# Sharing the queries' layout between VectorE and ScalarE at a group's seam, with the first segment ahead of y's rest columns

## The chip, the cores and the metric

The kernel runs on one core of a Trainium2 chip. The metric is the time on the device in microseconds (us), the median of several executions. The engines named here are TensorE (PE in the profile, its weight loads PEld), VectorE (DVE), ScalarE (ACT), GpSimd (POOL) and SyncE (SP), whose queue issues the transfers between memories.

## What is computed

A small vision tower over 64 images of 96x96x3: 36 tokens an image, a token embedding, one attention block and one feed-forward block, each on layer-normalised tokens and added to its input. The part that matters here is the attention (T = 36 tokens, C = 256, H = 16 heads, L = 72 latent columns):

```python
Wdkv = x @ latent_w + latent_b
q = jnp.einsum('btc,hcl->bhtl', x, Wd_w) + Wd_b[None, :, None, :]
scores = jnp.einsum('bhtl,bsl->bhts', q, Wdkv) / sqrt(d_head)
scores = jnp.where(causal, scores, -jnp.inf)
attn = jax.nn.softmax(scores, axis=-1)
y = jnp.einsum('bhts,bsl->bhtl', attn, Wdkv)
z = jnp.transpose(y, (0, 2, 1, 3)).reshape(b, t, h * 72)
return z @ out_w + out_b
```

Keys and values are the same latent columns. The kernel splits each float32 operand into a float16 high and a float16 low part and adds three products.

## The kernel before

The 64 images are eight groups (GROUPS) of eight images (G), 288 token columns a group (GT). Every engine runs the same software pipeline: `pipeline` calls a prologue and then `step(g)` for g = 0 to 9. In step g the scores of group g are turned to shares of the softmax, the values of group g-1 are multiplied, the output product of group g-2 is made, and the queries of group g+1 are made and laid out. `early(g, n)` is g < n. Each engine's order is written out by hand; engines meet only through counting semaphores.

The end of a step is called a seam here: seam g stands at the end of step g, and there the queries of group g+1 become ready for their scores. Queries take this way:

1. TensorE makes ten chunks (nine of queries, one of keys) in `q_chunk` (L634); ScalarE keeps the high part (`q_high`, L807, and L812 for the keys), VectorE the low part (`q_low`, L922, L925).
2. SP moves each chunk from `qp` to `qT`, with the 72 latent columns on the partitions (`move_q`, L582). Every transfer adds 16 to `q_moved`.
3. VectorE lays `qT` out for the scores (`tile_q`). The 36 tokens of an image are four segments of eight tokens (NJ = 4) and four rest tokens. A segment is two copies of 72x1024 into `qt` (L936: high and low part), the rest columns are two copies of 72x512 into `qt_rest` (L940). After each segment VectorE adds one to `q_segments`, after the rest one to `q_tiled`.
4. TensorE makes 108 small score products (`score`, L659): 24 a segment and 12 for the rest. It waits once ahead of each segment. From step 2 to 6 the scores stand between the products of `out_first` (L712): nine products first, then six scores after each of the eighteen others. At the end of the prologue and of steps 0 and 1 they stand alone.

Beside it runs y, the result of the values. For each image TensorE writes y to a PSUM bank, ScalarE keeps the high part (`y_high`, L829), VectorE the low part (`y_low`, L1004). The rest tokens of all eight images come last in the step: `y_high_rest` (L833) and `y_low_rest` (L1009), which adds one to `y_rest_lo`. On that SP waits in `move_z`, which then issues nine transfers from y to `z` (L592). The next step needs them twice: ScalarE's first copy of y waits for all nine before it writes y again (`act.wait_ge(z_moved, 16 * LC * g)` in `y_high`), and TensorE waits for them ahead of its first output product (`out_second`).

VectorE's order at a seam is the low part of the keys (L925), `y_low_rest` (L1009), `tile_q` (L936, L940), then the low part of the shares (L1048), and at the start of the next step the mask (`add_mask`, L951), which waits for the scores. ScalarE's is keys (L812), `y_high_rest` (L833), v (L895), then `out_keep` twice (L865), which empties the output product's banks.

Of the kernel before, what the change touches and what calls it, by code (L numbers as in the profile page):

```python
# [25 lines left out]
TOK = GRID * GRID  # L26
# [34 lines left out]
def vit_tower(nc, x, consts, tok_w, lat_w, lat_b, wd_w, wd_b, out_w, out_b, w_gate, w_up, w_down, out):  # L61
# [3 lines left out]
    with ExitStack() as whole:  # L65
# [381 lines left out]
        with ExitStack() as two:  # L447
# [43 lines left out]
            q_lo = sem("q_lo")  # L491
            q_moved = sem("q_moved")
            q_segments = sem("q_segments")
            q_tiled = sem("q_tiled")
            scores = sem("scores")
            masked = sem("masked")
            top_done = sem("top_done")
# [23 lines left out]

            Y_BANKS = (6, 2)
            Q_BANKS = (0, 3)
            SCORES = 3 * (NJ * G + PAIRS)
            LEAD = 3 * LC - SCORES // 6

# [36 lines left out]
            def y_rest(part):  # L563
                return y[:, :, part, :].rearrange("p h (i t) -> p h i t", i=G)[:, :, :, NJ * T8:TOK]

            def seg(t, n):
                off, m, w, _ = SEGS[n]
                return t[:, off:off + m * w].rearrange("p (m w) -> p m w", w=w)
# [5 lines left out]
            @block.sync  # L574
            def _(sp):
                def move_q(g):
                    for c in range(LC):
                        sp.wait_ge(q_lo, QN * g + c + 1)
                        if not early(g, 1) and c == 0:
                            sp.wait_ge(q_tiled, g)  # L580

                        sp.dma_start(qT[c:c + 7 * LC + 1:LC, :, :, :].rearrange("l h s t -> l h (s t)"),  # L582
                                     qp[:, c, :, :].rearrange("p s t -> p (s t)")).then_inc(q_moved, 16)

                def move_z(g):
                    if g == 0:
                        sp.wait_ge(ow_split, 3)
                    if g >= 2:
                        sp.wait_ge(out_psum, 2 * (g - 1))
                    sp.wait_ge(y_rest_lo, g + 1)  # L590
                    for c in range(LC):
                        sp.dma_start(z[:, g % 2, c, :, :].rearrange("p s t -> p (s t)"),  # L592
                                     y[c:c + 7 * LC + 1:LC, :, :, :].rearrange("l h s t -> l h (s t)")).then_inc(z_moved, 16)

                def step(g, has_scores, has_values, has_out, has_q):
                    if has_q:
                        move_q(g + 1)
                    if early(g, GROUPS) and not has_q:
                        load_ffn()
                    if has_values:  # L600
                        move_z(g - 1)

                def load_ffn():
                    sp.wait_ge(q_tiled, GROUPS)
                    sp.wait_ge(scores, GROUPS)
                    for n, w in enumerate((w_gate, w_up)):
                        sp.dma_start(ffn[n].rearrange("p (n c) -> p n c", n=NI), w.rearrange("(n p) c -> p n c", p=P)).then_inc(ffn_in, 16)
                    sp.dma_start(ffn[2].rearrange("p (m i) -> p m i", m=KC),
                                 w_down.rearrange("(m p) i -> p m i", p=P)).then_inc(ffn_in, 16)

                pipeline(sp, step, lambda: move_q(0))

            @block.tensor
            def _(pe):
# [24 lines left out]
                def score(g, k):  # L639

                    n, i, part = k // (3 * G), k // 3 % G, k % 3
                    if k == 0:
                        pe.wait_ge(q_lo, QN * (g + 1))
                        if not early(g, 1):
                            pe.wait_ge(masked, g)
                        if not early(g, 2):
                            pe.wait_ge(y_lo, G * (g - 1))
                    if k % (3 * G) == 0:
                        pe.wait_ge(*((q_segments, NJ * g + n + 1) if n < NJ else (q_tiled, g + 1)))
                    qq, kk = ((0, 0), (0, 1), (1, 0))[part]  # L650
                    if n < NJ:
                        w = SEGS[n][2]
                        bank, col = ((3, 0), (3, 64), (2, 0), (2, 192))[n]
                        dst = ps[:, bank, col + i * w:col + (i + 1) * w]
                        rows, keys = qt[:, qq, n, i, :], kst[:, i, 2 * kk, 0:w]
                    else:
                        dst = ps[:, 3, 192 + 2 * TOK * i:192 + 2 * TOK * (i + 1)]
                        rows, keys = qt_rest[:, qq, i, :], kst[:, 2 * i:2 * i + 2, 2 * kk, :]
                    mm = pe.matmul(dst, rows, keys, start=(part == 0), stop=(part == 2))  # L659
                    if k == SCORES - 1:  # L660
                        mm.then_inc(scores, 1)
# [139 lines left out]
            def _(act):  # L801
# [13 lines left out]
                def sum_weights(n):  # L815

                    act.wait_ge(ffn_in, 48)
                    nc.scalar.activation(ternary[n], ffn[n], ACT.Abs, accum_out=sums[:, n:n + 1]).then_inc(sums_act, 1)

                def aT_keep(g, n):  # L820
                    act.wait_ge(turned, 5 * g + n + 1)
                    width = PAIRS * P if n == 0 else 8 * P
                    nc.scalar.copy(aT[:, n, 0:width], ps[0:3 * TOK, 4 + n % 2, :].bitcast(F16)[:, 0:width]).then_inc(aT_act, 1)
# [11 lines left out]
                def step(g, has_scores, has_values, has_out, has_q):  # L835
# [55 lines left out]
                    if has_scores:  # L891
                        act.wait_ge(v_turned, g + 1)
                        if not early(g, 1):
                            act.wait_ge(pv, G * g)
                        nc.scalar.copy(v[:, :, :].rearrange("p i l -> p (i l)"),  # L895
                                       ps[0:3 * TOK, 5, :].bitcast(F16)[:, 0:G * L]).then_inc(v_kept, 1)
                    if at(g, GROUPS):
                        act.wait_ge(mean_steps, 4)
                        for n in range(3):
                            nc.scalar.activation(ffn[n], ffn[n], ACT.Identity, bias=magic[:, 0:1], scale=wscale[:, n:n + 1]).then_inc(w_rounded, 1)  # L900
# [10 lines left out]
                def first():  # L911
                    for c in range(QN):
                        q_high(0, c)

                pipeline(act, step, first)

            @block.vector
            def _(dve):
# [7 lines left out]
                                                 scalar=kbias[:, 0:1], in1=kst[:, :, 0, :].rearrange("p i (r w) -> p i r w", w=GRID),  # L926
                                                 op0=ALU.add, op1=ALU.subtract).then_inc(q_lo, 1)

                def tile_q(g):
                    dve.wait_ge(q_moved, 16 * LC * (g + 1))  # L930
                    if not early(g, 1):
                        dve.wait_ge(scores, g)
                    tokens = [qT[:, :, part, :].rearrange("l h (i t) -> l i h t", i=G) for part in range(2)]
                    for j in range(NJ):
                        for part in range(2):
                            ins = dve.tensor_copy(qt[:, part, j, :, :].rearrange("l i (h t) -> l i h t", h=H),  # L936
                                                  tokens[part][:, :, :, j * T8:(j + 1) * T8])
                        ins.then_inc(q_segments, 1)
                    for part in range(2):
                        ins = dve.tensor_copy(qt_rest[:, part, :, :].rearrange("l m (b h t) -> l (m b) h t", b=2, h=H),  # L940
                                              tokens[part][:, :, :, NJ * T8:TOK])
                    ins.then_inc(q_tiled, 1)

                def add_mask(g):
                    dve.wait_ge(scores, g + 1)
# [65 lines left out]
                def step(g, has_scores, has_values, has_out, has_q):  # L1011
# [12 lines left out]
                    for i in range(G):  # L1024
                        if has_values:
                            y_low(g - 1, i)
                        q(i + 2)
                        if early(g, 1) and i >= G - 3:
                            third = i - (G - 3)
                            part = slice(third * LC // 3, (third + 1) * LC // 3)  # L1030
                            dve.wait_ge(ow_hi_done, third + 1)
                            dve.scalar_tensor_tensor(out=ow_lo[:, part, :], in0=ow[:, part, :], scalar=shrink[:, 2:3], in1=ow_hi[:, part, :],
                                                     op0=ALU.mult, op1=ALU.subtract).then_inc(ow_split, 1)
                        if has_values and i == 1:
                            aT_keep(g - 1, 3)
                        if has_values and i == 3:
                            aT_keep(g - 1, 4)
                        if has_scores and i == 3:
                            totals(g)
                    if has_values:  # L1040
                        y_low_rest(g - 1)
                    if has_q:
                        tile_q(g + 1)
                    if has_scores:
                        dve.wait_ge(share_hi, g + 1)
                        for n in range(NJ + 1):
# [15 lines left out]
                def first():  # L1062
                    for c in range(QN):
                        q_low(0, c)
                    tile_q(0)

                pipeline(dve, step, first)

# [337 lines left out]
```

## Time and profile before

| | us |
|---|---|
| time, median of three runs | 456.12 (454.03 to 456.50) |
| the profiled execution, its time | 454.22 |
| its span | 452.1 |
| busy: TensorE's matmuls | 339.8 |
| busy: VectorE | 319.5 |
| busy: ScalarE | 257.9 |
| busy: GpSimd | 166.9 |
| VectorE's y waits for ScalarE (L1004) | 22.6 idle before it |
| TensorE's scores wait for VectorE's layout (L659) | 18.4 idle before it |
| TensorE's output products wait for z (L712) | 12.2 idle before it |

Between the span and the time of the profiled execution lie 2.1 us. No engine is busy all the time, so what bounds a step is a chain over several engines, and it is read from the waits inside it. Granted clock is the TensorE clock as a share of full speed (2.4 GHz); half of it is 1.2 GHz. Over the span its mean is 0.888.

### The profile page before, as it was taken

How to read it: one execution, taken by the hardware profiler on the slowest of the kernel's cores; microseconds unless marked ns; L12 is line 12 of the kernel's file. 1: busy time of each engine (PE TensorE's matmuls, PEld its weight loads, DVE VectorE, ACT ScalarE, POOL GpSimd, SP SyncE). 2: the span in 40 equal slices, each digit the busy share in tenths (PEclk: the TensorE clock that was granted, in tenths of full speed). 3: DMA queues.
4: the chain of work that ended last, by engine and by line, in shares of the span. 5: the costliest groups of instructions: out<-in, count | busy, mean ns of one | idle time of the engine just before them, and what ended most of it. 6: DMA issues, size and time to landing. Idle time of an engine off the chain costs nothing. (4 is left out here: it accounts for less than half of the span.)

```text
span 452.1 us, 8807 instructions
## 1 busy us (share of the span) xinstructions
PE 339.8 (75%) x3281; PEld 257.3 (57%) x3281; DVE 319.5 (71%) x771; ACT 257.9 (57%) x442; POOL 166.9 (37%) x213
## 2 busy tenths in 40 slices
PE   0799797658497788979797987566493876678684
PEld 0799796345384667768585866354271334444342
DVE  2378967454787885988888787655615699998882
ACT  2365436424647374847657374383722468878885
POOL 1876973401211030111111030300004868888673
PEclk9999989687568698999999899886977589999998
DMA  8944000032213334334242434821300000000011
GB/s 317 310 113 185 1 1 1 25 95 57 60 26 95 124 86 128 99 96 119 84 137 84 124 93 141 279 87 32 117 1 0 0 4 12 32 27 25 23 38 58
DMA packets 33418, 37.71 MB, mean 83 GB/s; under 512 B 7776, under 2 KB 32608, under 8 KB 32864
## 3 DMA queue, kind: packets, MB, share of 16 engines
q1 hardware_dynamic: 33088, 37.05, 26.4%
q8 instruction: 26, 0.43, 0.4%
q10 hardware_dynamic: 288, 0.10, 0.1%
q14 instruction: 16, 0.13, 0.1%
HBM read 13.55 MB, written 2.36 MB: 35 GB/s over the span
## 5 line engine op out<-in xcount | busy, mean ns | idle before, releaser
L712 PE MATMUL ps<-z_memory,ow_hi 128*128 128x288 f16 x288 | 68.9, 301 | 12.2 <-DMA z_memory<-y 12.2
L1077 POOL TENSOR_TENSOR e<-s,top 128x64 f32<-128x64 f32 (+4 forms) x40 | 16.7, 451 | 123.0 <-DVE top L965 123.0
L1004 DVE TENSOR_TENSOR y<-ps,y 72x512 f16<-72x512 f32 x64 | 43.1, 675 | 22.6 <-ACT y L829 22.5
L807 ACT ACTIVATE qp<-ps,qbias 128x288 f16<-128x288 f32 x72 | 36.0, 501 | 36.1 <-PE ps L634 35.9
L829 ACT CAST y<-ps 72x512 f16<-72x512 f32 x64 | 37.0, 579 | 24.4 <-PE ps L698 18.2
L634 PE MATMUL ps<-xnT_hi,wq_hi 128*128 128x288 f16 x144 | 44.8, 311 | 6.0 <-DVE qp L922 3.5
L922 DVE SCALAR_TENSOR_TENSOR qp<-ps,qbias,qp 128x288 f16<-128x288 f32 x72 | 36.6, 510 | 16.7 <-ACT qp L807 16.1
L659 PE MATMUL ps<-kst,qt_memory 72*128 72x8 f16 (+3 forms) x768 | 31.5, 176 | 18.4 <-DVE qt_memory L936 18.4
L634 PE MATMUL ps<-xnT_lo,wq_hi 128*128 128x288 f16 x144 | 44.5, 309 | 0.0
L634 PE MATMUL ps<-xnT_hi,wq_lo 128*128 128x288 f16 x144 | 44.3, 308 | 0.0
L712 PE MATMUL ps<-z_memory,ow_lo 128*128 128x288 f16 x144 | 43.6, 303 | 0.0
L659 PEld LDWEIGHTS ps<-kst,qt_memory 72*128 72x128 f16 x768 | 28.6, 100 | 23.7 <-issue 21.0
L1234 POOL TENSOR_SCALAR xn<-h,mv,rstd 128x256 f32<-128x256 f32 x18 | 22.0, 1224 | 51.4 <-DVE rstd L1348 51.4
L1243 POOL TENSOR_TENSOR square<-relu 128x1024 f32<-128x1024 f32 x18 | 34.1, 1895 | 18.5 <-ACT relu L1274 16.1
L712 PEld LDWEIGHTS ps<-z_memory,ow_hi 128*128 128x128 f16 x288 | 28.8, 102 | 20.4 <-issue 13.9
L227 POOL TENSOR_SCALAR xo<-xr 128x768 f32<-128x768 f32 x17 | 36.3, 2138 | 10.3 <-PE ps L405 10.3
L1084 POOL TENSOR_TENSOR a<-e,rtotal 128x64 f32<-128x64 f32 (+4 forms) x40 | 17.4, 468 | 49.9 <-DVE rtotal L977 49.9
L696 PE MATMUL ps<-aT,v 108*72 108x512 f16 x64 | 26.1, 409 | 12.0 <-DVE y L1004 11.1
L420 PE MATMUL ps<-tokw_hi,xT_hi 128*128 128x256 f32 x108 | 33.2, 308 | 0.0
L1178 PE MATMUL ps<-wuT,xqT 128*128 128x512 bf16 x72 | 19.8, 400 | 17.0 <-DVE act_h L1316 17.0
L420 PE MATMUL ps<-tokw_lo,xT_hi 128*128 128x256 f32 x108 | 31.7, 293 | 0.0
L420 PE MATMUL ps<-tokw_hi,xT_lo 128*128 128x256 f32 x108 | 31.6, 293 | 0.0
(165 smaller groups left out, 910.1 us busy)
## 6 DMA issues: line engine op xcount, KB each, us to landing
qT_memory<-qp SPq DMA_DIRECT2D x72, 144.0 KB
z_memory<-y SPq DMA_DIRECT2D x72, 144.0 KB
xr<-in_x_dram SPq DMA_DIRECT2D x2, 2304.0 KB, 11.7
xr<-in_x_dram SPq DMA_DIRECT2D x2, 1152.0 KB, 8.8
out_dram<-h SPq DMA_DIRECT2D x18, 128.0 KB, 1.7
wd<-in_L_attn_Wd_w_dram SPq DMA_DIRECT2D x2, 576.0 KB
z_memory<-in_L_attn_out_w_dram SPq DMA_DIRECT2D x9, 128.0 KB
qT_memory<-in_L_ffn_w_gate_dram SPq DMA_DIRECT2D x1, 1024.0 KB, 7.5
```

Of the source, the lines that this page charges most:

```text
L227: pool.tensor_scalar(xo[:, u, :].rearrange("p (a r) -> p a r", r=RUN), xr[:, k % 2, :, w, :], 1.0, None, ALU.mult).then_inc(x_ordered, 1)
L420: mm = pe.matmul(ps[:, 4 + u, 0:C], a[:, u, c, :], wt[:, c, :], start=(c == 0 and n == 0), stop=(c == FC - 1 and n == 2))
L634: mm = pe.matmul(ps[0:m, Q_BANKS[c % 2], 0:GT], w, tokens, start=(n == 0), stop=(n == 3 * KC - 1))
L659: mm = pe.matmul(dst, rows, keys, start=(part == 0), stop=(part == 2))
L696: pe.matmul(ps[0:L, Y_BANKS[b], :].rearrange("p (h j t) -> p j h t", j=NJ, t=T8), v[:, i, :], aT[:, n, b * NJ * P:(b + 1) * NJ * P], start ...
L712: mm = pe.matmul(ps[:, m, 0:GT], w[:, c, m * P:(m + 1) * P], z[:, g % 2, c, part, :], start=(n == 0), stop=(n == 3 * LC - 1))
L807: nc.scalar.activation(qp[:, c, 0, :].rearrange("p (r w) -> p r w", w=GRID), by_row(ps[:, Q_BANKS[c % 2], 0:GT]), ACT.Identity, bias=qbias ...
L829: nc.scalar.copy(y[:, :, 0, i * TOK:i * TOK + NJ * T8], y_psum(i)).then_inc(y_hi, 1)
L922: dve.scalar_tensor_tensor(out=qp[:, c, 1, :].rearrange("p (r w) -> p r w", w=GRID), in0=by_row(ps[:, Q_BANKS[c % 2], 0:GT]), scalar=qbias ...
L1004: dve.tensor_tensor(y[:, :, 1, i * TOK:i * TOK + NJ * T8], y_psum(i), y[:, :, 0, i * TOK:i * TOK + NJ * T8], ALU.subtract).then_inc(y_lo, 1)
L1234: pool.tensor_scalar(xn[:, p % 2, i, :], tile_of(2 * p + i), mv[:, p % 2, i, 0:1], rstd[:, p % 2, i:i + 1], ALU.subtract, ALU.mult).then_i ...
L1243: pool.tensor_tensor(square[:, s % 2, :], relu[:, s % 2, :], relu[:, s % 2, :], ALU.mult).then_inc(square_done, 1)
```

## The change

VectorE lays out segments 0 to 2 (DVE_SEGS = 3) and ScalarE segment 3 and the rest columns (ACT_SEGS = 2 semaphore steps). ScalarE's `tile_q` stands behind v and ahead of `out_keep`, and waits for the same transfers. On VectorE the first segment, with the wait for the transfers in front of it, now precedes `y_low_rest`; segments 1 and 2 follow it. TensorE and SP wait on the two counters that replace `q_tiled`. What is computed, the transfers and TensorE's order stay as they were.

```diff
+            DVE_SEGS = NJ - 1
+            ACT_SEGS = NJ + 1 - DVE_SEGS
...
+            def q_segment(part, j):
+
+                tokens = qT[:, :, part, :].rearrange("l h (i t) -> l i h t", i=G)
+                if j < NJ:
+                    return qt[:, part, j, :, :].rearrange("l i (h t) -> l i h t", h=H), tokens[:, :, :, j * T8:(j + 1) * T8]
+                return qt_rest[:, part, :, :].rearrange("l m (b h t) -> l (m b) h t", b=2, h=H), tokens[:, :, :, NJ * T8:TOK]
...
                         if not early(g, 1) and c == 0:
-                            sp.wait_ge(q_tiled, g)
+                            sp.wait_ge(q_segments, DVE_SEGS * g)
+                            sp.wait_ge(q_tiled_act, ACT_SEGS * g)
...
                 def load_ffn():
-                    sp.wait_ge(q_tiled, GROUPS)
+                    sp.wait_ge(q_segments, DVE_SEGS * GROUPS)
+                    sp.wait_ge(q_tiled_act, ACT_SEGS * GROUPS)
...
                     if k % (3 * G) == 0:
-                        pe.wait_ge(*((q_segments, NJ * g + n + 1) if n < NJ else (q_tiled, g + 1)))
+                        pe.wait_ge(*((q_segments, DVE_SEGS * g + n + 1) if n < DVE_SEGS else (q_tiled_act, ACT_SEGS * g + n - DVE_SEGS + 1)))
...
+                def tile_q(g):
+                    act.wait_ge(q_moved, 16 * LC * (g + 1))
+                    if not early(g, 1):
+                        act.wait_ge(scores, g)
+                    for j in range(DVE_SEGS, NJ + 1):
+                        for part in range(2):
+                            ins = nc.scalar.copy(*q_segment(part, j))
+                        ins.then_inc(q_tiled_act, 1)
...
+                    if has_q:
+                        tile_q(g + 1)
...
+                    tile_q(0)
...
+                    if has_q:
+                        tile_q(g + 1, (0,))
                     if has_values:
                         y_low_rest(g - 1)
                     if has_q:
-                        tile_q(g + 1)
+                        tile_q(g + 1, range(1, DVE_SEGS))
...
-                    tile_q(0)
+                    tile_q(0, range(DVE_SEGS))
```

VectorE at seam 1, the first that has both y's rest columns and a layout, in the kernel before: kst is the keys, y the rest columns (72x16x8x4), qt_memory the segments, qt_rest the rest, ap the shares, s the masked scores.

```order
L925 SCALAR_TENSOR_TENSOR kst<-ps,kbias,kst 72x8x36 [waits q_hi]
L1009 TENSOR_TENSOR y<-ps,y 72x16x8x4 [waits y_rest_hi]
L936 COPY qt_memory<-qT_memory 72x1024 [waits scores,q_moved]
L936 COPY qt_memory<-qT_memory 72x1024 x7
L940 COPY qt_rest<-qT_memory 72x512 x2
L1048 TENSOR_TENSOR ap<-a,ap 128x8x8 [waits share_hi]
L1048 TENSOR_TENSOR ap<-a,ap 128x8x16
L1048 TENSOR_TENSOR ap<-a,ap 128x8x24
L1048 TENSOR_TENSOR ap<-a,ap 128x8x32
L1048 TENSOR_TENSOR ap<-a,ap 128x4x36
L951 TENSOR_TENSOR s<-ps,mask 128x64 [waits less_top,scores]
```


The same place in the changed kernel:

```order
L949 SCALAR_TENSOR_TENSOR kst<-ps,kbias,kst 72x8x36 [waits q_hi]
L960 COPY qt_memory<-qT_memory 72x1024 [waits scores,q_moved]
L960 COPY qt_memory<-qT_memory 72x1024
L1028 TENSOR_TENSOR y<-ps,y 72x16x8x4 [waits y_rest_hi]
L960 COPY qt_memory<-qT_memory 72x1024 x4
L1069 TENSOR_TENSOR ap<-a,ap 128x8x8 [waits share_hi]
L1069 TENSOR_TENSOR ap<-a,ap 128x8x16
L1069 TENSOR_TENSOR ap<-a,ap 128x8x24
L1069 TENSOR_TENSOR ap<-a,ap 128x8x32
L1069 TENSOR_TENSOR ap<-a,ap 128x4x36
L970 TENSOR_TENSOR s<-ps,mask 128x64 [waits less_top,scores]
```


The wait for `q_moved` and two copies now stand ahead of y's rest columns, and four copies are gone from behind them.

ScalarE at seam 2, the first with an output product, in the kernel before: y's rest columns, v, the output product's banks (outT), then the next step's first copies.

```order
L833 CAST y<-ps 72x16x8x4 [waits pv]
L895 COPY v<-ps 108x576 [waits pv,v_turned]
L865 ACTIVATE outT<-ps,obias,out_scale 128x6x48 [waits out_psum] x2
L823 COPY aT<-ps 108x512 [waits turned]
L807 ACTIVATE qp<-ps,qbias 128x288 [waits q_moved,q_psum]
L823 COPY aT<-ps 108x1024 [waits turned]
```


The same place in the changed kernel:

```order
L854 CAST y<-ps 72x16x8x4 [waits pv]
L916 COPY v<-ps 108x576 [waits pv,v_turned]
L838 COPY qt_memory<-qT_memory 72x1024 [waits scores,q_moved]
L838 COPY qt_memory<-qT_memory 72x1024
L838 COPY qt_rest<-qT_memory 72x512 x2
L886 ACTIVATE outT<-ps,obias,out_scale 128x6x48 [waits out_psum] x2
L844 COPY aT<-ps 108x512 [waits turned]
```


Four copies, with the wait for the transfers, now stand between v and outT.

## Rows read from the trace of the kernel before

**Rows 1.** Instructions from 95 to 330 us grouped by line and shape: busy, mean ns

```profile
L936 DVE COPY qt_memory<-qT_memory 72x1024 f16<-72x1024 f16 x64 | 22.1, 417 | 2.3 <-DMA qT_memory<-qp 2.3
L1009 DVE TENSOR_TENSOR y<-ps,y 72x512 f16<-72x512 f32 x8 | 5.5, 686 | 0.6 <-ACT y L833 0.6
L940 DVE COPY qt_rest<-qT_memory 72x512 f16<-72x512 f16 x16 | 3.9, 283 | 0.0
...
L829 ACT CAST y<-ps 72x512 f16<-72x512 f32 x64 | 37.0, 579 | 24.4 <-PE ps L698 18.2 <-DMA z_memory<-y 6.2
L823 ACT COPY aT<-ps 108x1024 f16<-108x1024 f16 x8 | 8.1, 1012 | 2.6 <-PE ps L678 2.6
```

**Rows 2.** Timeline of VectorE at seams 1 to 4: start, duration in us

```profile
147.30 0.69 DVE L1009 TENSOR_TENSOR y<-ps,y 72x512 f16<-72x512 f32 x1
...
172.39 0.69 DVE L1009 TENSOR_TENSOR y<-ps,y 72x512 f16<-72x512 f32 x1
173.01 2.77 DVE L936 COPY qt_memory<-qT_memory 72x1024 f16<-72x1024 f16 x8
...
180.21 1.02 DVE L951 TENSOR_TENSOR s<-ps,mask 128x64 f32<-128x64 f32 x4 [2.87 <-PE ps L659]
...
184.49 0.68 DVE L1004 TENSOR_TENSOR y<-ps,y 72x512 f16<-72x512 f32 x1
...
198.03 0.69 DVE L1009 TENSOR_TENSOR y<-ps,y 72x512 f16<-72x512 f32 x1
199.11 2.77 DVE L936 COPY qt_memory<-qT_memory 72x1024 f16<-72x1024 f16 x8 [0.39 <-DMA qT_memory<-qp]
...
205.14 1.02 DVE L951 TENSOR_TENSOR s<-ps,mask 128x64 f32<-128x64 f32 x4 [1.70 <-PE ps L659]
...
209.42 0.68 DVE L1004 TENSOR_TENSOR y<-ps,y 72x512 f16<-72x512 f32 x1
...
222.96 0.69 DVE L1009 TENSOR_TENSOR y<-ps,y 72x512 f16<-72x512 f32 x1
...
233.87 0.68 DVE L1004 TENSOR_TENSOR y<-ps,y 72x512 f16<-72x512 f32 x1
```

**Rows 3.** Timeline of TensorE's matmuls at seam 0 and seam 2

```profile
123.72 2.74 PE L659 MATMUL ps<-kst,qt_memory 72*128 72x8 f16 x96 [4.44 <-DVE qt_memory L936]
...
173.91 0.29 PE L659 MATMUL ps<-kst,qt_memory 72*128 72x8 f16 x6 [1.26 <-DVE qt_memory L936]
...
175.01 0.30 PE L659 MATMUL ps<-kst,qt_memory 72*128 72x16 f16 x6
```

**Rows 4.** Moved bytes per slice; windows 144:148, 170:174, 195:200, 220.5:224.5 and 181:185

```profile
GB/s 184 173 104 23 69 115 35 104 115 58 184 173 173 184 138 115 12 92 104 46 92 104 69 161 173 173 161 150 127 0 0 0 0 0 0 0 0 0 0 0
...
GB/s 115 46 104 81 81 161 173 243 161 127 104 127 115 138 150 138 150 161 161 115 81 69 69 46 12 0 0 0 0 0 0 0 0 0 0 0 0 0 0 0
...
GB/s 212 194 166 46 223 74 74 74 111 166 166 157 120 92 101 111 120 129 157 166 120 92 74 65 28 18 28 18 9 0 0 0 0 0 0 0 0 0 0 0
...
GB/s 104 81 92 69 115 92 173 196 173 173 184 138 161 138 184 184 196 184 184 58 23 12 0 0 0 0 0 0 0 0 0 0 0 0 0 0 0 0 0 0
...
GB/s 184 184 184 185 184 184 184 184 184 92 184 173 199 0 0 0 0 0 0 0 0 0 0 0 0 0 0 0 0 0 0 0 0 58 115 58 46 58 58 196
```

**Rows 5.** Timeline of ScalarE: y's first copy in steps 2, 4, 5, 7

```profile
158.14 0.58 ACT L829 CAST y<-ps 72x512 f16<-72x512 f32 x1 [0.57 <-DMA z_memory<-y]
...
208.59 0.58 ACT L829 CAST y<-ps 72x512 f16<-72x512 f32 x1 [0.17 <-DMA z_memory<-y]
...
233.08 0.58 ACT L829 CAST y<-ps 72x512 f16<-72x512 f32 x1 [0.20 <-DMA z_memory<-y]
...
285.12 0.58 ACT L829 CAST y<-ps 72x512 f16<-72x512 f32 x1 [2.79 <-DMA z_memory<-y]
```

**Rows 6.** Windows; after engines' busy times TensorE's clock, DMA share, GB/s

```profile
172.00:183.00 11.00, 9.74 (x165) 7.85 (x162) 8.06 (x26) 3.82 (x8) 0.00 (x0) 0.84 0.41 126
198.00:209.00 11.00, 9.28 (x170) 7.71 (x168) 8.83 (x31) 4.36 (x8) 0.00 (x0) 1.00 0.39 123
```

More of the change, by code:

```diff
@@ L493, in vit_tower @@
             q_segments = sem("q_segments")
-            q_tiled = sem("q_tiled")
+            q_tiled_act = sem("q_tiled_act")
             scores = sem("scores")
@@ L927, in q_low, with tile_q @@
                                                  op0=ALU.add, op1=ALU.subtract).then_inc(q_lo, 1)
[L929 to L934, printed above, removed]
+                def tile_q(g, js):
+                    if js[0] == 0:
+                        dve.wait_ge(q_moved, 16 * LC * (g + 1))
+                        if not early(g, 1):
+                            dve.wait_ge(scores, g)
+                    for j in js:
                         for part in range(2):
-                            ins = dve.tensor_copy(qt[:, part, j, :, :].rearrange("l i (h t) -> l i h t", h=H),
-                                                  tokens[part][:, :, :, j * T8:(j + 1) * T8])
+                            ins = dve.tensor_copy(*q_segment(part, j))
                         ins.then_inc(q_segments, 1)
[L939 to L942, printed above, removed]
                 def add_mask(g):
```

## The prediction

> **What bounds the kernel now.** I read four views in this order. First the groups by line and shape, for prices: a copy of 72x1024 takes VectorE 417 ns and one of 72x512 283 ns; y's rest columns take it 686 ns; ScalarE needs 579 ns for 512 elements and 1012 ns for 1024 [rows 1]. Then VectorE's timeline at the seams. At seam 2 y's rest columns start at 172.39, the layout at 173.01, and the mask of the next step at 180.21 after 2.87 us of waiting for the scores; at seam 3 the layout starts 0.39 us late, because the queries' transfers had not landed [rows 2]. So VectorE's own length at a seam of steps 2 to 6 ends nowhere on the path: it always waits afterwards. Its early part is on the path, twice. TensorE waits 1.26 us for the first segment and then runs through segment two without a wait, 1.10 us later [rows 3]. And y's rest columns release the nine transfers to z, for which the next step's first copy of y on ScalarE waits at 158.14, 208.59, 233.08 and 285.12, the last time 2.79 us [rows 5]. Third, the rate of the transfers in slices, which shows when the last bytes of the queries arrive [rows 4]. Last the clock [rows 6].
>
> **When the queries land.** Each row of rows 4 is a window cut into 40 slices. At seam 3 the slices are 0.125 us long and 29 are not zero, so the bytes end at 198.62; VectorE, which waited for them, started at 199.11 [rows 2, 4]. From last byte to start I take 0.49 us. The same count gives last bytes at 146.9 (seam 1), 172.5 (seam 2) and 222.7 (seam 4), thus a possible start of the layout at 147.39, 172.99, 199.11 and 223.19. Against the start of y's rest columns (147.30, 172.39, 198.03, 222.96) that is 0.09, 0.60, 1.08 and 0.23 us later [rows 2, 4]. Seams 5 and 6 have the pattern of seam 2. So in the old order y's rest columns (0.61 us from start to start) filled a gap in which VectorE would otherwise have waited for the queries.
>
> The Trainium skill says otherwise of that gap (DMA: Bandwidth & Descriptors, Anatomy of one DMA): a transfer has a fixed cost of about 2.0 us, most of it the receipt after the last byte. By that figure the new wait would be 1.5 us longer at every seam and the sum some 9 us larger. The start at 173.01, 0.51 us after seam 2's last byte, excludes it here [rows 2, 4].
>
> **Part 1: the first segment ahead of y's rest columns, gain.** It is six seams, 1 to 6. The segment could start 0.61 us earlier, but only where the queries are there. The gain at its start is 0.5 us at seam 1, 0.0 at seams 2 and 3, 0.4 at seam 4, about 0 at 5 and 6. Then y's rest columns stand between the first and the second segment: the second is ready 0.67 + 0.61 + 0.67 us after the start of the layout, plus 0.2 until TensorE starts it (173.91 is 0.9 after 173.01, of which the two copies are 0.69). That is 2.15, where TensorE wants it 0.9 + 1.1 = 2.0 after [rows 2, 3]. So TensorE waits 0.15 there, and what seam 4 gains is mostly given back. I put the scores' end at -0.2 (seam 4) to +0.2 (seam 3), and 0 over all.
>
> **Part 2: y's rest columns later, cost.** Nothing else stands behind the new wait except what follows on VectorE's queue, but SP waits for this one instruction, with nine transfers behind it. Their start moves by the lag just read plus the first segment's 0.67 us: 0.76 at seam 1, 1.27 at seam 2, 1.75 at seam 3, 0.90 at seam 4, and 1.27 taken for 5 and 6. Who is late then is ScalarE's first copy of y in the next step (0.58), then VectorE's (L1004), and its chain of low parts paces the rest of the step. How much slack there is: after steps 3 and 4 ScalarE's copy started at 208.59 and 233.08, so VectorE could have started at 209.21 and 233.70, and started at 209.42 and 233.87, since it was still busy. The slack is 0.2 us [rows 2, 5]. From the mask to the next rest columns it took 17.82 us both after seam 2, where ScalarE had no wait for z, and after seam 3, where it had one of 0.17 (198.03 - 180.21, 222.96 - 205.14): such a small wait was free, and nothing later in the step has slack to swallow a bigger one [rows 2]. Per seam:
> - seam 1: 0.76, all of it, since the wait at 158.14 is there already. +0.76.
> - seam 2: the last bytes for z came at 182.3, so they landed at 182.79; now 184.06, plus 0.62 is 184.68 against 184.49 [rows 2, 4]. +0.2. Seam 5 like it, +0.2.
> - seam 3: 1.75 - 0.21 = +1.5.
> - seam 4: 0.90 - 0.17 = +0.7.
> - seam 6: 1.27, all of it, since ScalarE waits 2.79 there and the weights' loads that share the transfers stand behind z on SP's queue. +1.2.
>
> Sum of part 2: +4.6 us.
>
> **Part 3: two segments' worth on ScalarE.** VectorE drops two copies of 1024 and two of 512, some 1.1 us a seam from start to start. No row shows ScalarE copying this layout; the bounds are its copy of 1024 from PSUM, 1.01 us, and, if short runs cost it, twice that. I take the row: 2 x 1.01 + 2 x 0.58 = 3.2 us at each of eight layouts. It starts when v is done (at seam 2 about when the queries land, 173.0), so segment four is ready at 175.0 and the rest at 176.2. TensorE reaches segment four not before 173.91 + 3 x 1.10 = 177.2 [rows 3]. Behind the four copies stand only the two copies that empty the output banks, one of which has 3.5 us more before the next. With the products between, the cost is 0, and double prices still leave it at 0. At seam 0 and in the prologue the scores run alone, 96 in 2.74 us, paced by the layout [rows 3]. There ScalarE has segment four after 2.0 us and TensorE wants it after about 2.7, so the end is no longer VectorE's: between 0 and the two dropped copies of 512 (0.4 us) are won at each, and I take 0.2. The low part of the shares also comes earlier; together -0.4 us. At seam 1 the same gain runs into z's transfers and counts nothing. With double prices ScalarE would be last there and it is +1.
>
> The Trainium skill has a rule against this part (ScalarE: Activation LUTs, Rules for kernel authors): simple elementwise work belongs on VectorE, up to about three times faster in 16-bit. The rows give 1012 against 417 ns, 2.4 times [rows 1]. Were the two engines in a row, that would cost 3.2 - 1.1 = 2.1 us a seam; they work side by side, so it costs nothing before ScalarE is the last.
>
> **The sum.** +4.6 - 0.4 + 0.0 = +4.2 us. Against the profiled execution that is 454.2 + 4.2 = 458.4. It lies 1.9 under the median, which would give 460.3. Executions differ in how many seams run part of the scores at half clock: seam 2 has a mean of 0.84 and seam 3 of 1.00, and the scores end 1.2 us later there (2.87 against 1.70 of waiting) [rows 2, 6]. A slow seam hides the lateness of z, so part of that 1.9 is no longer seen. I take the middle, **459.4**.
>
> **Rivals.**
> - *The lateness of z is hidden but at seams 1 and 6* (chance 0.22). For it: half of the waits were only 0.2 us long, and a step that meets half clock has slack. Then +2.0 - 0.4 = +1.6, so 456 to 457.7, no difference.
> - *The first segment really starts earlier and TensorE follows* (0.10). It decides on the queries landing before y's rest columns start, and on z still in time. Then 0.6 less 0.15 at five seams and 0.4 are won, less the sure 0.7 at seams 1 and 6: -2, 454. Against it stand the wait of 0.39 at seam 3 and last bytes 0.1 us after the start at seam 2. This is the faster side.
> - *TensorE's clock falls while it waits for z* (0.13). At seam 2 it fell after 1.26 us of idling. If the new waits of 1 to 2 us at seams 1, 3, 4 and 6 each bring a stretch at half clock of the size seen, 1.2 us, the sum is 4.2 + 4.8 = +9: 463 to 465.
>
> That leaves 0.55 for the forecast. **The range**: ends of the forecast itself are +2.5 (each lag 0.3 smaller) and +6 (each 0.3 larger), 456.7 to 462.1; with the first rival and a part of the third, 455.7 to 463. About 0.5%, 2.3 us, is what a measurement of this kernel can tell from no change. Faster 0.09, within it 0.22, slower 0.69.
>
> **What the profile after would show.** VectorE waits for the queries ahead of the first segment at seams 2 to 6, 0.2 to 1.1 us each, and y's rest columns start about 0.67 us behind that. ScalarE's idle time for z grows from 6.2 to some 10 us or more. TensorE's wait for the first segment is nearly what it was and a small one for the second appears; none for ScalarE's segments. ScalarE's copies of 1024 take about 1.0 us. It would be wrong if the queries were there without a wait, if the distance from mask to rest columns stayed at 17.8 us at seams 3 and 4 although z came late, or if TensorE waited for ScalarE's rest columns.

## The result and the profile after

The changed kernel takes 460.20 us, median of six runs (458.24 to 463.87), against 454.93 us for the kernel before in six runs of the same kind (454.03 to 456.50). The ratio is 1.0121, with a 95% interval of 1.0075 to 1.0166. In a second set of runs beside the experiments it is 1.0126 (1.009 to 1.0162; 460.78 against 454.52 us). So the change is slower by 1.2%, some 5.5 us. The profiled execution is one of the shorter ones: 458.24 us with a span of 456.1, 4.0 us more than before.

From the page of the changed kernel: busy time, share and count of each engine, then groups by line with busy time, mean ns, the idle time before them and its cause.

```profile
PE 338.4 (74%) x3272; PEld 255.5 (56%) x3281; DVE 311.2 (68%) x739; ACT 281.4 (62%) x474; POOL 166.9 (37%) x213
...
L724 PE MATMUL ps<-z_memory,ow_hi 128*128 128x288 f16 x288 | 68.8, 301 | 18.2 <-DMA z_memory<-y 18.2
L1023 DVE TENSOR_TENSOR y<-ps,y 72x512 f16<-72x512 f32 x64 | 43.0, 676 | 28.0 <-ACT y L850 28.0
...
L671 PE MATMUL ps<-kst,qt_memory 72*128 72x8 f16 (+3 forms) x768 | 32.1, 176 | 17.0 <-DVE qt_memory L960 17.0
```

VectorE has 8 us less to do than before and ScalarE 24 us more. What grew is idle time: TensorE's output products wait 18.2 us for z, where they waited 12.2, and y's low parts on VectorE 28.0 us, where they waited 22.6. TensorE's wait for the layout fell only from 18.4 to 17.0 us.

VectorE's timeline at seam 1, at seam 2 and on to the mask after seam 3 (start, duration, idle before; L960 is the layout, L1028 y's rest columns, L970 the mask, L1023 y's low part, L949 the keys):

```profile
147.04 0.68 DVE L1028 TENSOR_TENSOR y<-ps,y 72x512 f16<-72x512 f32 x1
...
172.68 0.76 DVE L960 COPY qt_memory<-qT_memory 72x1024 f16<-72x1024 f16 x2 [0.60 <-DMA qT_memory<-qp]
173.36 0.68 DVE L1028 TENSOR_TENSOR y<-ps,y 72x512 f16<-72x512 f32 x1
...
179.88 1.02 DVE L970 TENSOR_TENSOR s<-ps,mask 128x64 f32<-128x64 f32 x4 [3.35 <-PE ps L671]
...
185.72 0.69 DVE L1023 TENSOR_TENSOR y<-ps,y 72x512 f16<-72x512 f32 x1 [1.48 <-ACT y L850]
...
198.88 0.52 DVE L949 SCALAR_TENSOR_TENSOR kst<-ps,kbias,kst 72x288 f16<-72x288 f32 x1 [0.95 <-ACT kst L824]
...
200.45 0.76 DVE L960 COPY qt_memory<-qT_memory 72x1024 f16<-72x1024 f16 x2 [1.06 <-DMA qT_memory<-qp]
...
207.60 1.02 DVE L970 TENSOR_TENSOR s<-ps,mask 128x64 f32<-128x64 f32 x4 [3.29 <-PE ps L671]
```

At seam 2 the layout starts at 172.68 after 0.60 us of waiting for the queries, and y's rest columns only then, at 173.36. At seam 3 the wait is 1.06 us. Before, the rest columns stood in that gap [rows 2]. What follows is on ScalarE's timeline, y's first copy of steps 2 to 7:

```profile
157.79 0.58 ACT L850 CAST y<-ps 72x512 f16<-72x512 f32 x1 [1.43 <-DMA z_memory<-y]
...
185.11 0.58 ACT L850 CAST y<-ps 72x512 f16<-72x512 f32 x1 [1.94 <-DMA z_memory<-y]
...
211.73 0.58 ACT L850 CAST y<-ps 72x512 f16<-72x512 f32 x1 [0.84 <-DMA z_memory<-y]
...
236.72 0.58 ACT L850 CAST y<-ps 72x512 f16<-72x512 f32 x1 [1.27 <-DMA z_memory<-y]
...
262.69 0.58 ACT L850 CAST y<-ps 72x512 f16<-72x512 f32 x1 [1.99 <-DMA z_memory<-y]
...
288.97 0.58 ACT L850 CAST y<-ps 72x512 f16<-72x512 f32 x1 [3.00 <-DMA z_memory<-y]
```

All six wait for z now, 10.5 us in sum against 3.7 at four of them before [rows 5]. The mask of step 3 starts at 179.88 and this copy at 185.11, 5.23 us behind it; after seam 3 of the kernel before it was 208.59 - 205.14 = 3.45 us [rows 2, 5].

How a step answers to that can be read from two distances on VectorE, from the first row of the mask to the keys, and from the keys to the next mask. With them stands the distance from the mask to y's first copy, the lateness of z (us; from the starts in the two timelines; a dash where there was no wait):

| step | mask to y's first copy, before / after | mask to keys, before / after | keys to next mask, before / after |
|---|---|---|---|
| 2 | 5.84 / 6.45 | 19.61 / 20.23 | 8.30 / 8.31 |
| 3 | - / 5.23 | 17.35 / 19.00 | 7.58 / 8.72 |
| 4 | 3.45 / 4.13 | 17.35 / 17.90 | 7.10 / 6.67 |
| 5 | 3.49 / 4.55 | 17.35 / 18.33 | 8.31 / 6.92 |
| 6 | - / 5.27 | 17.34 / 19.04 | 7.11 / 6.89 |

In steps 3 to 6 the mask to keys distance is 17.35 us as long as z comes no later than about 3.6 us behind the mask, and 17.35 plus all of the rest if it comes later: 17.35 + 5.23 - 3.6 = 18.98 (read: 19.00), 17.88 (17.90), 18.30 (18.33), 19.02 (19.04). The 3.6 is read off these rows; the run with the order alone, below, tests it on four others. The last column holds two things: the clock (about 1.2 us more where a seam runs partly at half clock) and the earlier first segment (0.2 to 0.4 less at seams 4 to 6). The windows around seams 2, 3 and 5 give the granted clock (behind the engines' busy times):

```profile
172.00:183.00 11.00, 9.72 (x164) 7.63 (x162) 6.98 (x24) 6.83 (x12) 0.00 (x0) 0.84 0.38 123
198.00:209.00 11.00, 9.26 (x161) 7.56 (x159) 5.76 (x19) 6.45 (x12) 0.00 (x0) 0.84 0.34 106
...
247.00:258.00 11.00, 10.04 (x178) 8.57 (x176) 6.63 (x19) 8.68 (x18) 0.14 (x1) 1.00 0.35 105
```

Before, seams 2 and 5 were the slow ones; now they are 2 and 3. Two of five each time, so from seam 2 to seam 6 the clock did not make the difference. Behind the last layout it may add a little: around the wait for z in step 7 three windows of 3 us have clocks of 0.95, 0.50 and 0.98 before (283 to 292) and 0.70, 0.50 and 0.67 now (287 to 296).

### The profile page after: what moved, and what is told of

It is laid out like the page before. It is cut to its first block and busy times, and to the rows that moved or that the text cites. A ratio compares the mean times of both kernels' runs of the same rounds, so it can differ in the third digit from the quotient of the medians.

```text
span 456.1 us, 8805 instructions
## 1 busy us (share of the span) xinstructions
PE 338.4 (74%) x3272; PEld 255.5 (56%) x3281; DVE 311.2 (68%) x739; ACT 281.4 (62%) x474; POOL 166.9 (37%) x213
## 5 line engine op out<-in xcount | busy, mean ns | idle before, releaser
L724 PE MATMUL ps<-z_memory,ow_hi 128*128 128x288 f16 x288 | 68.8, 301 | 18.2 <-DMA z_memory<-y 18.2
L1023 DVE TENSOR_TENSOR y<-ps,y 72x512 f16<-72x512 f32 x64 | 43.0, 676 | 28.0 <-ACT y L850 28.0
## 6 DMA issues: line engine op xcount, KB each, us to landing
xr<-in_x_dram SPq DMA_DIRECT2D x2, 2304.0 KB, 11.8
```

The lines of the kernel that those rows point to most:

```text
L724: mm = pe.matmul(ps[:, m, 0:GT], w[:, c, m * P:(m + 1) * P], z[:, g % 2, c, part, :], start=(n == 0), stop=(n == 3 * LC - 1))
L1023: dve.tensor_tensor(y[:, :, 1, i * TOK:i * TOK + NJ * T8], y_psum(i), y[:, :, 0, i * TOK:i * TOK + NJ * T8], ALU.subtract).then_inc(y_lo, 1)
```

## The experiments

### The change again

> The change itself once more, so that the three parts run beside it on one chip. Every theory expects what was measured, 1.012 times the kernel before, +4 to +6 us.

460.78 us (458.8 to 461.5, six runs) against 454.52 us (453.15 to 457.31, 17 runs): 1.0126 (1.009 to 1.0162). It stands for the base of the next three, which ran beside it.

### ScalarE's share alone

```diff
-                    if has_q:
-                        tile_q(g + 1, (0,))
                     if has_values:
                         y_low_rest(g - 1)
                     if has_q:
-                        tile_q(g + 1, range(1, DVE_SEGS))
+                        tile_q(g + 1, range(DVE_SEGS))
```

> ScalarE lays out segment four and the rest columns, but y's rest columns stay ahead of VectorE's first segment, as before. Theory Z (the whole loss is that the transfers to z start later): they start as before, so -0.5 to +0.5 us, ScalarE's idle time for z stays near 6 us. Rival S (ScalarE's 3.2 us of copies a seam hold something back): +3 to +5 us here. Rival O (the second segment comes too late for TensorE): 0, like Z.

453.61 us (452.94 to 454.63, twelve runs), ratio 0.9979 (0.996 to 0.9998). ScalarE's 3 us of copies a seam cost nothing, which rules out rival S; the 0.9 us won are a little more than the 0.5 that theory Z allowed. The profile shows where they can lie: step 1 takes 17.59 us from mask to keys (145.20 - 127.61), where the kernel before took 19.60. Of this 0.3 us show in four more profiles with ScalarE's share (19.29 or 19.30 in the change, in its later profile, with two segments ahead and with a short z) against three without it (19.56 to 19.60 in the kernel before, with the order alone and with a short z). The rest goes with the clock of this one execution. The same window in both traces, the kernel before first (the clock stands behind the five engines' busy times):

```profile
128.00:131.00 3.00, 3.00 (x23) 2.53 (x22) 1.65 (x5) 1.06 (x2) 0.00 (x0) 0.50 0.03 5
...
128.00:131.00 3.00, 3.00 (x30) 2.55 (x29) 2.31 (x8) 1.60 (x3) 0.00 (x0) 0.76 0.03 5
```

From 140 to 146 it is 0.89 and 0.54 there, and 1.00 here. From the list of waits of this run (us in total, times, longest):

```profile
ACT y L850 <- DMA z_memory<-y: 7.3, 4, 3.1
```

### The order alone

```diff
...
+                    if has_q:
+                        tile_q(g + 1, (0,))
                     if has_values:
                         y_low_rest(g - 1)
                     if has_q:
-                        tile_q(g + 1)
+                        tile_q(g + 1, range(1, NJ + 1))
...
```

(On the kernel before; VectorE keeps all ten copies. `tile_q` is also rewritten to take the segments that it lays out, and waits ahead of the first.)

> VectorE lays out everything, as before, but its first segment stands ahead of y's rest columns. Theory Z: z starts as late as in the change, so +4 to +5 us and ScalarE idle 12 to 14 us for z. Rival S: 0 to -2 us, since ScalarE has nothing more to do. Rival O: +4 as well.

461.05 us (460.01 to 465.29, six runs), ratio 1.0156 (1.0115 to 1.0196). The median is 6.5 us up, more than the 4 to 5 of theory Z, and the interval overlaps that of the change. The order by itself is the whole loss. Steps 3 to 6 of its trace also test the line from mask to keys: y's first copy comes 5.31, 4.34, 3.95 and 5.27 us behind the mask, which gives 19.06, 18.09, 17.70 and 19.02, and the distances are 19.08, 18.11, 17.72 and 19.04 us. The same row of its list of waits has nearly twice the time:

```profile
ACT y L829 <- DMA z_memory<-y: 13.4, 7, 3.3
```

### Two segments ahead of y's rest columns

```diff
                     if has_q:
-                        tile_q(g + 1, (0,))
+                        tile_q(g + 1, (0, 1))
                     if has_values:
                         y_low_rest(g - 1)
                     if has_q:
-                        tile_q(g + 1, range(1, DVE_SEGS))
+                        tile_q(g + 1, range(2, DVE_SEGS))
```

> The change with two segments instead of one ahead of y's rest columns, so that z starts 0.67 us later at six seams, and the second segment 0.6 us earlier. Theory Z: every one of the six seams waits for z already, so 6 x 0.67 = +4.0 us on top of the change, +8 us against the kernel before. Rival O: TensorE gets its second segment without a wait, so less than the change, +2 to +3.5 us. Rival S: as the change, +4.

468.51 us (465.59 to 470.93, six runs), ratio 1.0302 (1.0261 to 1.0343). Rival O falls: with no gap between the first two segments the kernel is 8 us slower than the change, not faster. But theory Z missed the size: 14 us against the kernel before, where it said 8. The trace of this run (a long one, 470.93 us) shows what came on top. In step 3 y's first copy waits 3.93 us for z:

```profile
187.36 0.58 ACT L850 CAST y<-ps 72x512 f16<-72x512 f32 x1 [3.93 <-DMA z_memory<-y]
```

and from there on TensorE's clock, 1.00 until then, is down (windows; the clock stands behind the five engines' busy times):

```profile
183.00:186.00 3.00, 0.93 (x8) 0.51 (x6) 1.50 (x6) 0.43 (x2) 1.84 (x5) 1.00 0.49 154
186.00:189.00 3.00, 1.58 (x10) 1.23 (x11) 1.03 (x2) 1.41 (x3) 0.24 (x1) 0.57 0.22 64
189.00:192.00 3.00, 3.00 (x17) 2.00 (x16) 1.33 (x4) 0.79 (x3) 0.00 (x0) 0.50 0.18 49
192.00:195.00 3.00, 3.00 (x26) 2.21 (x25) 1.69 (x3) 2.14 (x4) 0.00 (x0) 0.79 0.18 49
...
243.00:246.00 3.00, 2.07 (x16) 1.69 (x16) 1.51 (x3) 1.45 (x3) 1.00 (x3) 0.74 0.31 96
246.00:249.00 3.00, 3.00 (x19) 2.02 (x17) 1.70 (x4) 1.38 (x3) 0.00 (x0) 0.69 0.21 55
...
271.00:274.00 3.00, 1.80 (x12) 1.43 (x13) 1.14 (x3) 1.56 (x3) 1.20 (x3) 0.62 0.36 115
274.00:277.00 3.00, 3.00 (x21) 2.12 (x21) 1.61 (x3) 1.33 (x3) 0.00 (x0) 0.81 0.21 55
```

TensorE is busy for 0.93 of the 3 us from 183 to 186, and then gets half clock, 1.2 GHz, until past 192. The step's mask to keys distance is 23.76 us, where z's lateness alone (7.22 us behind the mask) gives 17.35 + 3.62 = 20.97: 2.8 us are left over and are put down to the clock. In steps 5 and 6 the same sum leaves 1.7 and 1.4 us over, and the last four of the windows, which follow their waits, have clocks of 0.74, 0.69, 0.62 and 0.81. Together that is 5.9 us. This execution is 16.4 us above the kernel before, 8.4 more than theory Z said, so the clock is most of the miss and not all of it. In the change's profiled execution the windows from 183 to 192 all have 1.00.

This is the third rival of the prediction, and it does not need the second segment. The later profile of the change itself (460.50 us) has it in step 6, behind a wait for z of 1.66 us on TensorE:

```profile
260.00:263.00 3.00, 1.47 (x11) 0.65 (x8) 2.04 (x7) 0.97 (x2) 1.30 (x4) 1.00 0.54 166
263.00:266.00 3.00, 2.86 (x18) 2.21 (x19) 1.71 (x3) 1.45 (x3) 0.77 (x2) 0.59 0.22 58
266.00:269.00 3.00, 3.00 (x26) 2.25 (x25) 2.17 (x4) 2.17 (x4) 0.00 (x0) 0.84 0.25 60
```

There mask to keys takes 20.83 us, where z's lateness of 5.40 us gives 19.15; in the first profile the same step, with a lateness of 5.27 us and the clock at 1.00, took 19.04. So one such fall cost 1.7 us. The length of the wait alone does not decide it: in step 3 of the later profile TensorE waits 1.64 us and the clock stays at 1.00.

### y's rest columns earlier, not later

On ScalarE:

```diff
                         if i == G - 1 and has_scores:
                             share_high((3, 4))
+                        if i == G - 1 and has_values:
+                            y_high_rest(g - 1)
                         q(i + 2)
...
-                    if has_values:
-                        y_high_rest(g - 1)
```

and on VectorE:

```diff
                             y_low(g - 1, i)
+                            if i == G - 1:
+                                y_low_rest(g - 1)
                         q(i + 2)
...
-                    if has_values:
-                        y_low_rest(g - 1)
```

> The kernel before with y's rest columns moved the other way: their two parts stand ahead of the keys on ScalarE and VectorE, so that the transfers to z start some 0.6 us earlier, in the gap in which VectorE waits for the keys. Theory Z: won is what the kernel before waits for z, at most 0.6 us at seams 1 and 6 and at the two seams behind the last layout, 0.2 at seams 3 and 4: -1 to -2.5 us, if the keys, now up to 0.6 us later, hold up nothing. A rival, that z only matters when it is later than before: 0.

451.96 us (450.53 to 453.37, six runs) against 454.73 us (453.37 to 455.77, eleven runs): 0.9941 (0.9918 to 0.9964), 2.8 us faster. The direction that theory Z asks for wins, by a little more than it promised, but its trace shows that z is only a part of it, and the condition that the later keys hold up nothing was not met. The keys are 0.48 us later (mask to keys 17.83 instead of 17.35 in steps 3 to 6), and keys to mask takes 6.45 instead of 7.10 in steps 4 to 6, since the layout now follows the keys 0.43 us behind, where it followed 1.07 behind: 0.17 us a step are won by that. Earlier z shows in steps 2 and 7, some 0.3 us in each: step 2 takes 19.79 us from mask to keys where 19.61 + 0.48 = 20.09 would be due, and in step 7 y's first copy stands 5.13 instead of 5.42 us behind the mask. And one seam (3) runs partly at half clock in this execution where two did, which is another 1.1 us. How the 2.8 us of the medians divide is not shown.

### The same with ScalarE's share

The two edits above on the changed kernel, with VectorE's three segments in one piece behind the keys.

> The same move of y's rest columns together with ScalarE's share of the layout, so that VectorE's first segment follows the keys at once and z is early too. Theory Z: -2 to -3.5 us, the sum of the move's gain, of the share's 0.9 us and of a first segment that starts as soon as the queries land. A rival, that ScalarE's and VectorE's work around the keys is itself on the path: 0 or slower.

451.02 us (448.66 to 451.56, six runs), 0.9915 (0.9891 to 0.9938). It is the fastest version with a full result here, 3.7 us under the kernel before, a little more than the 3.5 that theory Z allowed. In it, as in the run before it, the first segment is early, and a late z costs at most 0.4 us (in step 3, 18.26 us from mask to keys instead of 17.83). Its VectorE at seam 5 (y's rest columns, the keys, the layout, then the mask):

```profile
245.49 0.69 DVE L1028 TENSOR_TENSOR y<-ps,y 72x512 f16<-72x512 f32 x1 [0.65 <-ACT y L854]
246.28 0.51 DVE L949 SCALAR_TENSOR_TENSOR kst<-ps,kbias,kst 72x288 f16<-72x288 f32 x1
246.71 2.09 DVE L960 COPY qt_memory<-qT_memory 72x1024 f16<-72x1024 f16 x6
...
252.73 1.02 DVE L970 TENSOR_TENSOR s<-ps,mask 128x64 f32<-128x64 f32 x4 [2.78 <-PE ps L671]
```

The rest columns lie in the time in which VectorE had waited for the keys, the layout follows at 246.71, and the mask comes 6.45 us behind the keys. Whether ScalarE's share adds to the move by itself is not shown: the two intervals overlap.

### z out of the way, before and after

In both kernels three of nine transfers to z a group are made, and the output product reads each of the three chunks three times:

```diff
+            ZC = 3
...
-                    for c in range(LC):
+                    for c in range(ZC):
                         sp.dma_start(z[:, g % 2, c, :, :].rearrange("p s t -> p (s t)"),
...
-                    mm = pe.matmul(ps[:, m, 0:GT], w[:, c, m * P:(m + 1) * P], z[:, g % 2, c, part, :], start=(n == 0), stop=(n == 3 * LC - 1))
+                    mm = pe.matmul(ps[:, m, 0:GT], w[:, c, m * P:(m + 1) * P], z[:, g % 2, c % ZC, part, :], start=(n == 0), stop=(n == 3 * LC - 1))
...
-                        pe.wait_ge(z_moved, 16 * LC * (g + 1))
+                        pe.wait_ge(z_moved, 16 * ZC * (g + 1))
...
-                        act.wait_ge(z_moved, 16 * LC * g)
+                        act.wait_ge(z_moved, 16 * ZC * g)
```

> The kernel before with only three of the nine transfers to z a group; the output product reads each of these three chunks three times, so the projection of six chunks is left out of the result. z lands some 4 us earlier and TensorE's order is the same. By the waits of the profile of before -0.6 (seam 1), -0.4 (seams 3, 4), -2.8, -3.1 and about -4 (the last three): -9 to -11 us. It is the base for the next run.

442.92 us (440.86 to 444.1, five runs), 0.9734 (0.9708 to 0.9761), 11.8 us under the kernel before, a little more than the waits had promised.

> The change with the same three of nine transfers (the same part of the result left out). Theory Z: where z is in time everywhere the change loses nothing, and its earlier first segment is left, so it comes out 0 to 2 us faster than the run before this one. Rival S or O, where the loss lies in ScalarE's copies or in a late second segment: 4 us slower than that run, as with nine transfers.

441.59 us (438.68 to 442.99, six runs), 0.971 (0.9679 to 0.9741). This is the run that settles it. With nine transfers the change costs 5 to 6 us, with three it costs nothing: it is 1.3 us under its base, a difference that the intervals do not prove (the two profiles differ by 1.6 us already at the first mask, ahead of any of this). One step of VectorE in each, mask, keys and next mask. The kernel before with three transfers:

```profile
229.91 1.02 DVE L952 TENSOR_TENSOR s<-ps,mask 128x64 f32<-128x64 f32 x4 [1.70 <-PE ps L660]
...
247.26 0.51 DVE L926 SCALAR_TENSOR_TENSOR kst<-ps,kbias,kst 72x288 f16<-72x288 f32 x1 [0.96 <-ACT kst L813]
...
254.36 1.02 DVE L952 TENSOR_TENSOR s<-ps,mask 128x64 f32<-128x64 f32 x4 [1.70 <-PE ps L660]
```

and the changed one:

```profile
227.20 1.02 DVE L971 TENSOR_TENSOR s<-ps,mask 128x64 f32<-128x64 f32 x4 [2.27 <-PE ps L672]
...
244.55 0.51 DVE L950 SCALAR_TENSOR_TENSOR kst<-ps,kbias,kst 72x288 f16<-72x288 f32 x1 [0.95 <-ACT kst L825]
...
251.50 1.02 DVE L971 TENSOR_TENSOR s<-ps,mask 128x64 f32<-128x64 f32 x4 [2.27 <-PE ps L672]
```

Both take 17.35 us from mask to keys, so no step is longer; from keys to mask it is 7.10 and 6.95. That is the gain of the earlier first segment where nothing is paid for it: 0.15 us at this seam, 0.14 to 0.17 at seams 2, 4, 5 and 6, and nothing at seams 1 and 3, where the changed kernel takes 0.06 and 0.08 us more.

## Why the prediction was right, and where it was not

The forecast was +4.2 us against the profiled execution and 459.4 us; measured were 4.0 us between the two spans and 460.20 us. The mechanism held, but that the number came out so close is in part luck, in two ways. The spans' 4.0 us are made of -0.7 ahead of the first layout, where nothing was changed, -0.3 for ScalarE's share, +5.8 for the late z and -0.8 from keys to mask; the forecast had nothing, -0.4, +4.6 and 0. And the median of the kernel before is 454.93 us over six runs, where the forecast started from 456.12 over three: against the medians the change costs 5.3 us, where 459.4 stood only 3.3 above its base.

- **Where the queries land.** Right in kind, and within 0.4 us. The last byte plus 0.49 us gave a wait for the queries at seams 2 to 6; the waits are 0.60 and 1.06 us at seams 2 and 3, and 0.28 and 0.25 at 5 and 6. At seam 4 there was none, and 0.2 was foretold. Counted from the keys, y's rest columns start 0.8, 1.3, 1.8, 0.75, 1.0 and 1.0 us later at seams 1 to 6 (at seam 2: 173.36 - 171.57 against 172.39 - 171.91), where I had 0.76, 1.27, 1.75, 0.90 and twice 1.27. The fixed cost of about 2.0 us, which the prediction set aside, stands in the Trainium skill (DMA: Bandwidth & Descriptors, Anatomy of one DMA) for transfers that GpSimd issues. Those here are SyncE's, and the 0.49 us read from the trace are borne out by the waits.
- **Part 1, the first segment.** Right that it brings little, but not nothing: from keys to mask seams 1 to 6 take 0.8 us less in sum, most of it at seam 4 (0.43), where the forecast had it mostly given back, and at seams 5 and 6 (0.28 without the clock's part, and 0.22). The wait for the second segment, expected at every seam, shows at seam 1 alone, 0.43 us (TensorE's timeline of the changed kernel; scores at the prologue, at seam 1 twice, and at seam 2):

```profile
98.92 2.72 PE L671 MATMUL ps<-kst,qt_memory 72*128 72x8 f16 x96 [4.08 <-DVE qt_memory L960]
...
147.27 0.74 PE L671 MATMUL ps<-kst,qt_memory 72*128 72x8 f16 x24 [2.45 <-DVE qt_memory L960]
...
148.45 2.13 PE L671 MATMUL ps<-kst,qt_memory 72*128 72x16 f16 x72 [0.43 <-DVE qt_memory L960]
...
173.58 0.29 PE L671 MATMUL ps<-kst,qt_memory 72*128 72x8 f16 x6 [1.28 <-DVE qt_memory L960]
```

- **Part 2, y's rest columns.** The mechanism is shown by the two pairs of runs: the order alone makes the loss, and with a short z it is gone. The slack was put at 0.2 us behind the 3.45 of the kernel before, and the line 17.35 + lateness - 3.6 holds within 0.03 us at four steps. The sum was +4.6; the profile has +5.5 from mask to keys in steps 2 to 6 and some 0.3 after seam 6, so it was 1.2 us too small. Four of the six terms were mis-sized, by 0.9 to 1.5 us, and they cancel in part: +0.6 at seam 1 (forecast 0.76), +1.65 (0.2) at seam 2, +0.55 (1.5) at seam 3, +1.0 (0.7) at seam 4, +1.7 (0.2) at seam 5, about +0.3 (1.2) at seam 6. Seams 3 and 5 were mis-sized because I carried over which seams run at half clock. A slow seam ends its scores later and so hides z; seam 3 is slow now and seam 5 is not. Seam 2 was mis-sized because the nine transfers took longer there: from the end of the rest columns to y's first copy 9.9 us in the kernel before at seam 3, and here 185.11 - 174.04 = 11.1 at seam 2. At seam 6, where the weights' loads share the transfers, the same distance was 285.12 - 273.75 = 11.4 before and 288.97 - 278.58 = 10.4 now. A single profile did not hold these terms one by one, and their sum only within 1.2 us.
- **Part 3, ScalarE's share.** Its cost was right: 0 at the seams, the copies taking 1055 and 626 ns where I took 1012 and 579. Rows of the changed kernel, by line and shape:

```profile
L850 ACT CAST y<-ps 72x512 f16<-72x512 f32 x64 | 36.9, 579 | 31.8 <-PE ps L710 18.0 <-DMA z_memory<-y 13.7
...
L838 ACT COPY qt_memory<-qT_memory 72x1024 f16<-72x1024 f16 x16 | 16.0, 1055 | 3.0 <-DMA qT_memory<-qp 2.8
...
L838 ACT COPY qt_rest<-qT_memory 72x512 f16<-72x512 f16 x16 | 9.2, 626 | 0.0
```

- **The gain in the prologue and at seam 0.** Its size came out, 0.35 us for 0.4, but by one of its two paths alone. I had called the scores paced by the layout, and that step failed. From the layout's start to the mask it took 4.41 and 4.40 us before and 4.38 at both now, and the 96 scores 2.74 us before and 2.72 now, although VectorE does less: at half clock (0.50 in both traces from 122 to 128) TensorE is as slow as the layout was, and sets the pace alone. The other path, the low part of the shares, brought 0.3 us at seam 0. Behind the last scores TensorE turns the shares, and the wait for VectorE's low part, which ended at 127.15 before and ends at 125.35 now, no longer holds it up (the kernel before, then the changed one):

```profile
126.30 0.88 PE L659 MATMUL ps<-kst,qt_rest 72*128 72x72 f16 x12
127.29 1.50 PE L678 MATMUL ps<-ident,ap 128*108 128x128 f16 x12
...
125.55 0.88 PE L671 MATMUL ps<-kst,qt_rest 72*128 72x72 f16 x12
126.23 1.51 PE L690 MATMUL ps<-ident,ap 128*108 128x128 f16 x12
```

That is 0.99 us from the one to the other before and 0.68 now, and step 1 is 0.30 us shorter from mask to keys (19.30 for 19.60). The 0.9 us that ScalarE's share won by itself is at the edge of its interval; 0.3 of it is this gain, and the rest stays open, beyond the clock of step 1 in that one profile.
- **The rivals.** That z stays hidden but at seams 1 and 6 fell with the waits at all six. The faster one fell with the landing of the queries. The falling clock did not happen in steps 3 to 6 of the profiled execution, but it is real: with two segments ahead some 5.9 us go with it, and in the change's own later profile 1.7 us. So the change's slower runs of up to 463.87 us can have it too; they have no profile, and how much of the median's rise is due to it is not shown.

## What to carry to other kernels

When an instruction is moved ahead of another to feed a waiting engine, first find out what the other one filled: here y's rest columns ran in the gap in which the moved work would have waited for its own data, so the move brought some 0.15 us a seam and delayed nine transfers by 0.75 to 1.8 us. In this kernel the instruction that releases a long chain of transfers belonged ahead of the one that releases compute paced elsewhere, and the better place for it was an earlier gap: moved there, it left the kernel 2.8 us faster. Before pricing such a delay, look for the distance that stays constant while the wait behind it is small: it gives the slack, and beyond it the price was one for one here as long as the clock held.

## What was not expected of the hardware

- The rigidity of the chain: in four traces (before, ScalarE's share alone, and the two with a short z) fifteen steps without a late z all have 17.34 or 17.35 us from mask to keys, and four of the changed kernel and four of the order alone follow the line within 0.03 us.
- A delay can cost nearly twice its length. Behind a wait for z in which TensorE was busy for 0.93 of 3 us, the granted clock was at or near half for some 6 us, and the step lost 2.8 us on top of the 3.6 of the late z; TensorE's waits of 0.4 to 1.5 us for z in steps 3 to 6 of the changed kernel's first profile left the clock at 1.00. Of two nearly equal waits in its later profile one, of 1.64 us, left it at 1.00, and with the other, of 1.66 us, it was 0.59 in the 3 us around its end.
- The same nine transfers took between 9.3 and 11.1 us from the instruction that releases them to the engine that waits for them, in one execution, without other loads beside them.
